# Moving the count remainder check of a GNN + MoE kernel from ahead of the token loop into it

### What is the reference?

```python
x = x + _L0_gnn_ref(_layernorm(x, axis=-1), edge_index, L0_gnn_W, L0_gnn_b)
x = x + _L0_ffn_ref(_layernorm(x, axis=-1)[None], ...)[0]      # 8 experts, top 2
x = x + _L1_gnn_ref(_layernorm(x, axis=-1), L1_gnn_wc, L1_gnn_wn, L1_gnn_bias, edge_index)
x = x + _L1_ffn_ref(_layernorm(x, axis=-1)[None], ...)[0]      # 8 experts, top 2

def _L1_gnn_ref(x, wc, wn, bias, edge_index):
    alpha = x @ wc
    beta = x @ wn
    src, dst = (edge_index[0], edge_index[1])
    sums = jax.ops.segment_sum(beta[dst], src, num_segments=x.shape[0])
    counts = jax.ops.segment_sum(jnp.ones_like(src, dtype=beta.dtype), src, num_segments=x.shape[0])
    gamma = sums / counts[:, None]
    return alpha + gamma + bias
```

### What does the change do?

ScalarE's eight passes over the remainder go, two by two, into the first four turns of its tile loop, behind the copies of the turn; the dummy square root ahead of them is dropped. VectorE's reduction of their sums, and the three operations on `wdeg`, go behind the fifth turn (i == 4); TensorE's transpose of the result, and VectorE's reading of it, behind the seventh (i == 6). Beside that, VectorE makes the low part of tile i at the end of turn i (before: of tile i - 1 in turn i, between the outputs and the normalisation of tile i), and TensorE computes `features(i - 1)` behind `transposes(i)` for every i from 1 on (before: `features(0)` stood ahead of `transposes(1)`). The small scratch tiles move from `cmp8` to `rt`.

```diff
-        parts_f = cmp8[:, 2, :]
-        any_left, any_row = cmp8[:, 0, :], cmp8[:, 1, 0:1]
+        parts_f = rt[:, 0, 0, :]
+        any_left, any_row = rt[:, 1, 0, :], rt[:, 2, 0, 0:1]
...
-                dve.wait_ge(indeg_ps, 1)
-                own(nc.vector.tensor_reduce(wdeg[:, :], PS[:, 5, 0:2 * NT].rearrange("p (i m) -> p i m", m=2), AX, ALU.add))
-                own(nc.vector.reciprocal(wdeg[:, :], wdeg[:, :]))
-                own(nc.vector.tensor_scalar(wdeg[:, :], wdeg[:, :], 1.0 / B_UP, None, ALU.mult))
-                dve.wait_ge(cb_ready, NT)
-                nc.vector.tensor_reduce(any_row, any_left, AX, ALU.max).then_inc(cb_seen, 1)
-
                 for i in range(NT + 3):
                     if i < NT:
                         take_outputs(i)
-                    if 2 <= i <= NT:
-                        low_of_token(i - 1)
                     if i >= 3:
                         add_alpha(i - 3)
                     if i < NT:
                         norm_tile(i, mid)
                     if 2 <= i < NT + 2:
                         low_of_beta(i - 2)
-                    if i == 0:
-                        low_of_token(0)
-                    if i == 1:
+                    if i < NT:
+                        low_of_token(i)
+                    if i == 4:
+                        dve.wait_ge(indeg_ps, 1)
+                        own(nc.vector.tensor_reduce(wdeg[:, :], PS[:, 5, 0:2 * NT].rearrange("p (i m) -> p i m", m=2), AX, ALU.add))
+                        own(nc.vector.reciprocal(wdeg[:, :], wdeg[:, :]))
+                        own(nc.vector.tensor_scalar(wdeg[:, :], wdeg[:, :], 1.0 / B_UP, None, ALU.mult))
+                        dve.wait_ge(cb_ready, NT)
+                        nc.vector.tensor_reduce(any_row, any_left, AX, ALU.max).then_inc(cb_seen, 1)
+                    if i == 6:
                         dve.wait_ge(cb_ps, 1)
                         own(nc.vector.tensor_reduce(parts_f[0:1, 0:1], PS[0:1, 5, P:2 * P], AX, ALU.max))
                         nc.vector.tensor_scalar(parts[0:1, :], parts_f[0:1, 0:1], 0.0, 1.0, ALU.is_gt, ALU.add).then_inc(parts_ready, 1)
...
-
-                pe.wait_ge(cb_seen, 1)
-                nc.tensor.transpose(PS[0:1, 5, P:2 * P], any_row, ident[:, :]).then_inc(cb_ps, 1)
                 pe.wait_ge(lo_done, split_before + 2 * DK)
-
                 for i in range(NT):
                     if i >= 2:
                         pe.wait_ge(mid.xnt_sb, i - 1)
                     transposes(i, mid, XN, i % 2)
-                    if i == 0:
-                        features(0)
-                    if i >= 2:
+                    if i >= 1:
                         features(i - 1)
+                    if i == 6:
+
+                        pe.wait_ge(cb_seen, 1)
+                        nc.tensor.transpose(PS[0:1, 5, P:2 * P], any_row, ident[:, :]).then_inc(cb_ps, 1)
                 features(NT - 1)
...
-                nc.scalar.activation(sm[:, 7, 0:1], eps_t[:, 0:1], ACT.Sqrt)
-                act.wait_ge(counts_in, 16)
-                for t in range(NT):
-                    if t > 0:
-                        act.wait_ge(cb_ready, t)
-                    nc.scalar.activation(abs_out, CAB[:, NT + t, :], ACT.Abs, accum_out=any_left[:, t:t + 1]).then_inc(cb_ready, 1)
                 act.wait_ge(y_stored, total * 16 + 16)
                 act.sem_inc(all_stored, 1)
...
+                act.wait_ge(counts_in, 16)
                 for i in range(NT):
                     deviation(i, mid)
                     act.wait_ge(mid.xnt_ps, i + 1)
...
                     if i >= 1:
                         high_of_beta(i - 1)
+                    if i < 4:
+                        for t in (2 * i, 2 * i + 1):
+                            if t > 0:
+                                act.wait_ge(cb_ready, t)
+                            nc.scalar.activation(abs_out, CAB[:, NT + t, :], ACT.Abs, accum_out=any_left[:, t:t + 1]).then_inc(cb_ready, 1)
                 high_of_beta(NT - 1)
```

### What did one profiled run look like?

How to read it: one execution, slowest core, us unless ns; L and a number is a source line. 1 busy time by engine, 2 the same in 40 slices (tenths; PEclk the granted TensorE clock), 3 DMA queues, 4 the chain that set the end, 5 groups by cost and what they waited for, 6 DMA issues and landing times. The chain is left out here.

```text
span 1144.5 us, 29954 instructions
## 1 busy us (share of the span) xinstructions
PE 998.5 (87%) x11880; PEld 775.0 (68%) x11881; DVE 644.6 (56%) x1287; ACT 392.7 (34%) x640; POOL 89.8 (8%) x135
## 2 busy tenths in 40 slices
PE   4799895898899999998999999999999499719990
PEld 2244443887889999987988999999998144504440
DVE  6998677998883376588422211248423475613334
ACT  1243334667752263575211111135313421201110
POOL 2000010010000000000000000000000400030003
PEclk9799997899989999998999999999999699859995
DMA  8331153499983066489300000024620480432225
GB/s 285 137 145 38 38 215 111 160 350 347 351 323 122 18 225 251 165 315 335 147 18 9 18 18 18 9 92 166 219 81 13 138 278 17 143 114 67 90 92 183
DMA packets 67680, 167.69 MB, mean 147 GB/s; under 512 B 5824, under 2 KB 18560, under 8 KB 67520
## 3 DMA queue, kind: packets, MB, share of 16 engines
q1 hardware_dynamic: 58688, 142.10, 34.5%
q0 software_dynamic: 6080, 19.93, 5.6%
q10 hardware_dynamic: 2880, 5.24, 1.2%
HBM read 143.40 MB, written 25.95 MB: 148 GB/s over the span
## 5 line engine op out<-in xcount | busy, mean ns | idle before, releaser
L1259 PE MATMUL PS<-R,U 128*128 128x128 f16 x9600 | 553.0, 221 | 21.2 <-DVE R L822 17.5
L1259 PEld LDWEIGHTS PS<-R,U 128*128 128x128 f16 x9600 | 548.8, 99 | 27.5 <-DVE R L822 18.4
L448 DVE SCALAR_TENSOR_TENSOR U<-U 128x1024 f16<-128x1024 f32 x192 | 222.2, 1217 | 47.8 <-ACT U L444 46.2
L444 ACT ACTIVATE U<-U 128x1024 f16<-128x1024 f32 x192 | 186.6, 1050 | 75.5 <-issue 67.6
L1259 PE MATMUL PS<-U,R 128*128 128x512 f16 x480 | 107.0, 379 | 0.0
L1539 ACT ACTIVATE R<-PS,R 128x128 f32<-128x128 f32 x160 | 44.5, 369 | 131.3 <-PE PS L1259 131.3
L822 DVE SCALAR_TENSOR_TENSOR R<-PS,R 128x512 f16<-128x512 f32 x20 | 13.8, 688 | 133.7 <-ACT R L1517 133.7
L1167 PE MATMUL PS<-U,R 128*128 x312 | 76.2, 406 | 13.2 <-DVE U L782 12.1
L1259 PEld LDWEIGHTS PS<-U,R 128*128 128x128 f16 x480 | 46.0, 98 | 52.2 <-DVE R L843 0.5
L782 DVE TENSOR_SCALAR U<-R 128x1024 f16 x156 | 74.7, 479 | 0.2
L1167 PEld LDWEIGHTS PS<-U,R 128*128 x312 | 32.2, 103 | 56.9 <-issue 26.5
(11 more groups left out here) (302 smaller groups left out, 794.1 us busy)
## 6 DMA issues: line engine op xcount, KB each, us to landing
U<-in_L_ffn_wv_dram SPq DMA_DIRECT2D x32, 1024.0 KB, 8.6
U<-in_L_ffn_w_dram SPq DMA_DIRECT2D x30, 1024.0 KB, 5.5
U<-in_L_ffn_wg_dram SPq DMA_DIRECT2D x28, 1024.0 KB, 7.4
U<-in_L_ffn_W_dram SPq DMA_DIRECT2D x24, 512.0 KB, 9.2
slots_y<-R ACTq DMA_DIRECT2D x20, 256.0 KB, 2.6
slots_x<-R SPq DMA_DIRECT2D x1, 4352.0 KB, 15.4
edge_counts<-R SPq DMA_DIRECT2D x16, 256.0 KB, 2.0
U<-in_L_ffn_wg_dram SPq DMA_DIRECT2D x2, 2048.0 KB, 15.3
```

The lines of the kernel that those rows point to most:

```text
L444: nc.scalar.activation(half(block, 0, range(PIECE)), piece, ACT.Copy, scale=W_UP).then_inc(hi_done, 1)
L448: nc.vector.scalar_tensor_tensor(half(block, 1, range(PIECE)), piece, W_UP, half(block, 0, range(PIECE)), ALU.mult, ALU.subtract).then_inc ...
L1259: last = nc.tensor.matmul(out, left(a), right(b), start=(start and n == 0 and a + b == 0), stop=(stop and n == len(pairs) - 1 and a == 1))
```

### How long did it take before?

| | |
|---|---|
| median of 3 executions | 1147.56 us (1146.15 to 1150.73) |
| the profiled execution: its own time / its span | 1146.15 us / 1144.5 us |
| granted TensorE clock, mean of the span | 0.932 |
| busy TensorE / VectorE / ScalarE over the span | 998.5 / 644.6 / 392.7 us |
| busy TensorE / VectorE / ScalarE, 873 to 897 us | 12.30 / 8.84 / 11.22 us, granted clock 0.73 |
| the same, 897 to 905 us | 3.30 / 5.46 / 0.89 us, granted clock 0.50 |
| the same, 905 to 925 us | 17.70 / 13.92 / 4.31 us, granted clock 0.84 |
| the same, 925 to 950 us | 25.00 / 18.23 / 5.32 us, granted clock 1.00 |

### What was expected?

TensorE was taken to pace the tile loop at 5.6 us a tile. Terms -2.4 + 1.3 + 5 + 2 + 0.5 + 4.7 + 1.5 gave about +12 us, hence 1159 us, range 1152.5 to 1165.

### What happened to the run time?

Slower: a run takes 0.96% more time than it did.

| | before | after |
|---|---|---|
| median of 4 executions each | 1149.14 us (1146.15 to 1150.74) | 1159.41 us (1158.12 to 1160.69) |
| ratio, after to before | | 1.0096, 95% interval 1.0079 to 1.0112 |
| the profiled execution: its own time / its span | 1146.15 / 1144.5 us | 1157.99 / 1156.3 us |

The kernel is 0.96% slower, some 11 us. To see where, the span is cut at two places that every kernel here has on TensorE: the start of the degree products that follow the last MoE product (881.76 us before, 882.66 after), and the start of the first neighbour products behind the tile loop (954.10 before, 965.53 after). Between them lie 72.34 us before and 82.87 after: 10.53 of the 11.8 us by which the spans differ. Ahead of it the two traces differ by 0.90 us, behind it by 0.37.

A forecast was written before the change was run, and what follows sets the result against it.

The forecast's parts named there:

- Only 2.4 us can be won in front: Ahead of the tile loop: VectorE's first tile, begun at 896.7 us, can start only when its second gather lands near 894.3; -2.4 us.
- The table load falls on the path, +1.3 us: First tile: the table load of the dropped dummy square root (1.28 us) may fall behind the tile's statistics; +1.3 us.
- Three pairs of passes in the loop, about 5 us: ScalarE, between copy of beta and next root: a pair costs 2.4 us; three turns lose 1.5 to 1.8 us each.
- VectorE waits in turn 6 for a transpose behind 24 products, 4.7 us: Turn 6: transpose stands behind 5.5 us of products, tile 7 begins only afterwards, TensorE idles 4 to 5 us; +4.7 in the sum.
- 1.5 for the clock: Behind TensorE's idle time of turn 6: half granted clock, as after the idle stretch before the loop; +1.5 us.
- The new order of the loop, 2 us: Loop start: first products wait until tile 1 is gathered, normalised and transposed; about 2 us.
- 0.5 for the lost slack: VectorE in the loop: a tile's low part stands ahead of the next tile's outputs, no slack; 0.1 us a turn, 0.5 summed.
- The way to the other side: Loop: passes fit ScalarE's waits for TensorE, turn 6's wait is short, only the front counts; 1145.5 us; faster given 0.05.

### Why was the prediction right, and where a term was off?

It forecast 1159 us, slower; measured were 1159.41 us, ratio 1.0096 (1.0079 to 1.0112). The kernel is slower because pieces of the check that had stood ahead of a loop paced by TensorE were put into it on engines that TensorE's next tile waits for. Below, the loop stage is the stretch on TensorE from the degree products behind the last MoE product to the first neighbour products: 72.34 us before, 82.87 after. Two pieces make most of its loss of 10.53 us: ScalarE's passes, some 5 us, and VectorE's wait in turn 6, 6 us. With the passes and the dummy root put back ahead of ScalarE's loop the kernel took 1152.39 us, 1.0047 of the kernel before, and its loop stage 6.40 us less than after; with only the transpose of the check put ahead of the products of turn 6 it took 1153.27 us, 1.0046, and its loop stage 5.08 us less. With both, and the old order of the loop, the kernel is 0.1% faster than before: 1146.09 us against 1147.33 on the same chip, ratio 0.9986 (0.9976 to 0.9996).

Point by point:

- **Only 2.4 us can be won in front.** Right. VectorE waited 10.8 us for the passes, but the gathers it needs land 3.6 us behind their issue, so taking the wait away moves the first tile by 2.38 us in the trace (14.95 to 12.57 us behind the degree products). With passes and loop order put back and the transpose ahead of the products, so that little but this is left of the change, the loop stage was 2.80 us shorter than before and the kernel 0.5 to 2.8 us faster. A wait is worth no more than the distance to what ends second.
- **The table load falls on the path, +1.3 us.** Right. The dropped dummy root had loaded the table while VectorE waited. After, the load of 1.28 us starts at 897.80, when tile 0's statistics are there, and statistics to root takes 1.56 us where it took 0.22. The Trainium skill (ScalarE: Activation LUTs, What ACT_TABLE_LOAD costs) states some 1283 ns for the load, which this trace shows; it adds a drain of 1380 ns, 2.66 us in all. No drain shows here: the root starts 1.30 us behind the start of the load, on an engine that had been idle for 18.53 us.
- **Three pairs of passes in the loop, about 5 us, as they stand ahead of the next tile's root.** Right. ScalarE has long waits in a turn, but they lie ahead of the copy of beta, and the passes stand behind it and ahead of the next root. That stretch was nearly the path already, so of the 2.4 us of a pair 1.26, 1.50 and 2.22 came back when the passes and the dummy root went back ahead of the loop: 4.98 us (some 0.6 of the 2.22 is a shorter stretch of half clock in the first products, 4.40 against 4.97 us). The pair of turn 0 cost nothing: ScalarE still waited 0.93 us behind it.
- **VectorE waits in turn 6 for a transpose behind 24 products, 4.7 us, and 1.5 for the clock.** Right in its mechanism and near in size: the turn was 10.59 us where it took 5.62 before, and the products behind the idle time took 3.79 us and not 2.75, 6.01 us in all. With the transpose ahead of the products, turn and clock together gave back 5.6 us of that. The products ahead of the transpose take 5.2 us from start to start, not 5.5: the rows of 2.75 us overlap, and a turn of 5.62 us is twice 2.59 us and 0.43 us for the transposes.
- **The new order of the loop, 2 us, and 0.5 for the lost slack.** This term was mis-sized: with the passes ahead of the loop and the transpose still behind the products, the new order costs 0.53 us of the loop stage in all. The step that failed was to set the later start of the first products against nothing. The old order pays as well: it leaves TensorE idle for 2.30 us between the products of tile 0 and tile 1, and the next twelve products then take 4.44 us and not 2.75. The new order starts 1.42 us later and runs that turn in 5.99 us instead of 7.30. That stretch stood in the trace of before and was not put into the sum.
- **Left out of the sum:** the three operations on `wdeg`, now with the reduction of the sums inside VectorE's turn 4. The four rows hold VectorE for 0.73 us between the low part of tile 4 and the outputs of tile 5, and the turn is 6.47 us where the next is 5.74; with the old order the same operations cost nothing (5.61). No run moved them alone. These 0.7 us are already counted in the 0.53 us of the order, which is a net of losses and gains.

The gap and the slow products in the first turns of the kernel before, timeline, TensorE alone:

```profile
910.61 0.60 PE L1338 MATMUL PS<-ident,R 128*128 128x128 f32 x4
913.50 0.63 PE L1338 MATMUL PS<-ident,R 128*128 128x128 f32 x4 [2.30 <-DVE R L1008]
913.97 4.44 PE L1344 MATMUL PS<-U 128*128 128x512 f16 x12
```

The terms gave +12.6 us for the loop stage, the trace shows +10.53. As measured they are -2.38 for the front, +1.34 for the table load, +4.98 for the passes, +6.01 for turn 6 with its clock and +0.53 for the order, 10.48 in all; the order's 2 us too much is nearly all of the difference. That the total met the forecast to 0.4 us is in part luck: the forecast was set from a median of before of 1147.56 us, which over the runs beside after was 1149.14.

The way to the other side, that the passes fit into ScalarE's waits and only the front counts, is ruled out: putting passes and dummy root back ahead of the loop was worth 0.49% of the time, and 4.98 of the 6.40 us came back in the turns that held the passes. The 1145.5 us given for that case do not come out of its two front terms either; -2.4 and +1.3 us give 1146.5.

### What carries over to other kernels?

Idle time on an engine is no place for extra work unless it lies where the work is put: ask, for each turn, what stands behind the inserted instruction in that engine's queue and who waits for it. A small step that goes through two engines should be handed over ahead of the long batch in the second engine's queue, never behind it: here one transpose of 0.27 us cost 5.1 to 5.6 us by standing behind 5.2 us of products. And a dummy activation that looks useless may be loading a table off the path; check where the load goes before dropping it.

### What did the runs show of the hardware?

The kernel before has a gap of 2.30 us in TensorE's work, from 911.20 to 913.50 us. Its clock did not fall in the gap: it was still full for the first microsecond of work behind it, and half from some 914.8 to 918.1 us, while TensorE was busy all the time. The same gap and the same slow products (4.44 us) stand in all three kernels with the old order of the loop and in none of the three with the new one, two of which have gaps of 1.44 us with full clock behind them. No run varied the length of the gap alone, so that this gap brought the clock down is argued, not shown. Busy time by stretch of the kernel before, and then of the kernel after, whose stretch from 912 to 953 us holds three gaps of 1.44 us and one of 0.66, and whose gap of 4.26 us ends at 953.26:

```profile
911.20:913.50 2.30, 0.01 (x1) 0.03 (x1) 1.54 (x4) 1.26 (x3) 0.53 (x1) 1.00 0.76 196
913.50:914.50 1.00, 1.00 (x7) 0.75 (x8) 1.00 (x2) 0.33 (x1) 0.00 (x0) 1.00 0.18 70
914.50:918.20 3.70, 3.70 (x11) 1.31 (x9) 2.91 (x6) 0.27 (x1) 1.28 (x2) 0.54 0.00 0
918.20:954.00 35.80, 35.80 (x177) 17.60 (x176) 23.75 (x44) 8.07 (x17) 0.61 (x1) 1.00 0.72 236
```

```profile
912.00:953.00 41.00, 32.02 (x155) 14.88 (x153) 25.66 (x53) 14.56 (x29) 3.36 (x4) 1.00 0.67 218
953.00:956.50 3.50, 3.24 (x11) 1.74 (x12) 2.00 (x4) 0.60 (x1) 0.00 (x0) 0.54 0.02 5
956.50:965.00 8.50, 8.50 (x41) 3.88 (x40) 2.07 (x3) 1.19 (x2) 0.00 (x0) 1.00 0.00 0
```

A granted clock near 0.5 is the lower of the two levels, 1.2 GHz, and 1.00 is 2.4 GHz. Twelve products of 512 columns take 2.59 us from start to start at full clock (216 ns each), and 5.01 us in the slowest case at half (903.01 to 908.02 us before, some 417 ns each). The Trainium skill (TensorE: Matmul & The Clock Gate, Wait — 56ns, not 53.3ns?) gives 215.7 ns at 2.4 GHz and 426.7 ns at 1.2 GHz for such a product; the first is what this trace has, and the second is near its slowest twelve. So here the gaps of 2.30 and 4.26 us cost their own length, and the half clock behind them 1.7 and 1.0 us more (4.44 and 3.79 us against 2.75). That the old loop order already paid this was not in the forecast's sum, and is a large part of why two orders so different cost nearly the same.
